# A causal attention and spiking feed-forward block on eight cores: the causal mask moved from TensorE into VectorE's maximum

**Profile.** One profiled execution on the slowest core, in us unless ns is written; L12 is line 12 of the kernel. 1 busy time (PEld: TensorE's weight loads), 2 busy tenths in 40 slices (PEclk: granted clock), 3 DMA queues, 4 the chain that ended last, 5 costly groups with the idle time before them and its releaser, 6 DMA issues.

```text
span 54.0 us, 1219 instructions; the slowest of 8 cores (51.6 to 54.0 us)
## 1 busy us (share of the span) xinstructions
PE 47.7 (88%) x355; PEld 43.1 (80%) x355; DVE 39.5 (73%) x149; ACT 30.8 (57%) x73; POOL 25.0 (46%) x52
## 2 busy tenths in 40 slices
PE   4999965899999999999999999999999999998000
PEld 3675515799998798779999999999999999997000
DVE  0017617999338998959999698399799549999950
ACT  0394777460787599985934767766462972820000
POOL 5505280981499100044006496953057395793300
PEclk9999999965599999999999999999999999999985
DMA  0494986100000000000000000000000000003341
GB/s 0 126 267 113 255 171 245 39 0 0 0 12 0 6 6 0 0 0 0 0 0 0 0 12 0 0 6 0 0 0 0 12 0 0 0 0 100 94 144 50
DMA packets 3110, 2.24 MB, mean 41 GB/s; under 512 B 288, under 2 KB 2848, under 8 KB 3104
## 3 DMA queue, kind: packets, MB, share of 16 engines
q1 hardware_dynamic: 2672, 1.77, 12.6%
q10 hardware_dynamic: 432, 0.39, 2.4%
HBM read 1.64 MB, written 0.52 MB: 40 GB/s over the span
## 4 chain that ended last, share of the span: by engine, by line
PE 69%; DVE 11%; DMA 6%; POOL 5%; issue 4%; ACT 1%; DVEq 0%; POOLq 0%
PE psum L427 15%; PE psum L459 10%; PE psum L257 10%; PE psum L259 9%; PE psum L258 9%; PE psum L417 7%; DVE spikes L896 6%; DMA x_in<-x 6%; PE psum L390 5%; DVE stats L793 2%; PE psum L434 2%; POOL rstd L1035 1%; POOL key_l L1058 1%; POOL rstd L1029 1%; PE psum L372 1%
## 5 line engine op out<-in xcount | busy, mean ns | idle before, releaser
L896 DVE SCALAR_TENSOR_TENSOR spikes<-psum,spikes 128x128 f32<-128x128 f32 x40 | 8.9, 284 | 1.6 <-PE psum L459 1.3
L427 PE MATMUL psum<-values,probs_t 128*128 128x128 f32 x72 | 9.2, 276 | 0.0
L427 PEld LDWEIGHTS psum<-values,probs_t 128*128 128x128 f32 x72 | 8.6, 192 | 0.0
L459 PE MATMUL psum<-wproj_sb,act 128*128 128x128 f32 x64 | 7.6, 275 | 0.0
L459 PEld LDWEIGHTS psum<-wproj_sb,act 128*128 128x128 f32 x64 | 7.4, 192 | 0.0
L651 ACT ACTIVATE relu<-psum 128x512 f32<-128x512 f32 x8 | 4.6, 598 | 3.1 <-PE psum L259 2.9
L793 DVE BATCH_NORM_STATS2 stats<-x_in 128x6 f32<-128x128 f32 x8 | 1.9, 282 | 5.2 <-DMA x_in<-x 5.2
L257 PE MATMUL psum<-h_h,wfc_h 128*128 128x256 f32 x16 | 4.9, 304 | 0.0
L417 PE MATMUL psum<-ident,probs 128*128 128x128 f32 x36 | 4.8, 273 | 0.0
L257 PE MATMUL psum<-key_h,q_h 128*128 128x384 f32 (+4 forms) x12 | 4.7, 390 | 0.0
L259 PE MATMUL psum<-h_h,wfc_l 128*128 128x256 f32 x16 | 4.5, 282 | 0.0
(11 more groups left out here) (127 smaller groups left out, 121.9 us busy)
## 6 DMA issues: line engine op xcount, KB each, us to landing
x_in<-x SPq DMA_DIRECT2D x4, 128.0 KB, 5.0
out<-y_out SPq DMA_DIRECT2D x8, 64.0 KB, 1.6
wfc_sb<-w_fc_t SPq DMA_DIRECT2D x1, 256.0 KB, 6.6
wproj_sb<-w_proj_t SPq DMA_DIRECT2D x1, 256.0 KB, 6.8
mod_b_sb<-w_mod_b SPq DMA_DIRECT2D x1, 192.0 KB, 6.5
qk_sb<-w_qk ACTq DMA_DIRECT2D x1, 129.5 KB, 2.9
mod_a_sb<-w_mod_a ACTq DMA_DIRECT2D x1, 128.0 KB, 3.6
gate_v_sb<-w_gate_v ACTq DMA_DIRECT2D x1, 128.0 KB, 6.8
```

The source lines that it names most:

```text
L427: last = mm(dst[:, 0:D], probs_t[t][:, k, :], values[:, k, :], start=k == 0, stop=k == t)
L459: last = mm(dst[:, i * P:(i + 1) * P], act2[c][:, j, own], wproj_sb[:, j, :], start=j == 0, stop=j == NF - 1)
L896: v.scalar_tensor_tensor(spikes[:, own, :], src, thetas[n], spikes[:, own, :], ALU.is_gt, ALU.add)\
```

**Timings so far.**

- time, median of 3 runs: 54.88 us (54.55 to 55.95)
- profiled execution, span of the slowest core (core 2): 54.0 us
- spans of the eight cores: 51.6 to 54.0 us
- PE busy: 47.7 us (88%)
- PE weight loads: 43.1 us (80%)
- DVE busy: 39.5 us (73%)
- ACT busy: 30.8 us (57%)
- POOL busy: 25.0 us (46%)
- share of the chain that ended last: PE 69%, DVE 11%, DMA 6%, POOL 5%, issue 4%

**Computes.**

```python
# x (8, 1024, 128), Wq/Wk/Wv (128, 128), W_fc (512, 128), W_proj (128, 512), c (8, 128), wmod (128, 768), all float32
mod = (silu(c) @ wmod).reshape(8, 6, 1, -1)
sa, ca, ga, sb, cb, gb = (mod[:, n] for n in range(6))
ga = (2 * (ga >= 0) - 1) * maximum(abs(ga), 0.25)      # gb likewise
h = layernorm(x) * (1 + ca) + sa
q, k, v = h @ Wq.T + bq, h @ Wk.T + bk, h @ Wv.T + bv
attn = where(causal, -inf, q @ k.T) / sqrt(128)
x = x + ga * (softmax(attn) @ v)
h = layernorm(x) * (1 + cb) + sb
y = square(relu(h @ W_fc.T)) @ W_proj.T
# five steps: mem = 0.9 * mem + y - (mem > 1); a spike where the new mem > 1
x = x + gb * (sum of the spikes / 5)
```

**Patch.** The mask is no longer added by a bf16 product into the scores' bank. GpSimd makes one float32 mask of 128x1024 (zero, with a triangle in its last 128 columns), and VectorE's `tensor_tensor_reduce` reads the scores from PSUM and the mask from SBUF, adds them, multiplies by -1, writes the negated masked scores to SBUF (`logits`) and keeps the row minimum of them. The exponential reads `logits` with a scale of -1, and a score bank is free once the maximum has been taken. The separate semaphore of the begun count is merged into another. One square on VectorE that read PSUM reads SBUF instead. The orders of all engines' lists, and the banks in `STEPS`, are new.

```diff
-        ident16 = sb("ident16", [P, P], BF16)
-        mask16 = sb("mask16", [P, P], BF16)
+        mask = sb("mask", [P, T])
...
+        logits = [sb(f"logits{t}", [P, (t + 1) * P]) for t in range(NT)]
...
-    SQUARE_FROM_BANK = [(1, 1)]
+    SQUARE_FROM_BANK = []
...
                 if kind == "S":
-                    return [(soft_step[i], 2)]
+                    return [(soft_step[i], 1)]
...
                 if t < BLOCKS:
                     n = max(keys, PAIR)
-                    three(dst[:, 0:n], q_h[:, own], q_l[:, own], key_h[:, 0:n], key_l[:, 0:n], stop=False)
-                    mm(dst[:, own], ident16[:, :], mask16[:, :], start=False, stop=True).then_inc(step_done, 1)
+                    three(dst[:, 0:n], q_h[:, own], q_l[:, own], key_h[:, 0:n], key_l[:, 0:n]).then_inc(step_done, 1)
                 else:
                     half = keys // 2
                     halves = score_halves(t)
                     for i in range(2):
                         part = slice(i * half, (i + 1) * half)
-                        three(halves[:, i, :], q_h[:, own], q_l[:, own], key_h[:, part], key_l[:, part], stop=i == 0)
-                    mm(halves[:, 1, half - P:half], ident16[:, :], mask16[:, :], start=False, stop=True)\
-                        .then_inc(step_done, 1)
+                        last = three(halves[:, i, :], q_h[:, own], q_l[:, own], key_h[:, part], key_l[:, part])
+                    last.then_inc(step_done, 1)
...
             t1(0)
+            q_bias_column()
+            gate_a_rows()
             keep_busy(1)
-            gate_a_rows()
-            q_bias_column()
+            t1(1)
             bias_rows()
-            t1(1)
             modulation_b()
             query(0)
+            value_rows(1)
+            value_rows(0)
             gate_b_rows()
-            value_rows(0)
             t1(2)
-            value_rows(1)
+            score(0)
             query(1)
+            score(1)
+            value_rows(2)
             t1(3)
-            value_rows(2)
-            score(1)
-            score(0)
             query(2)
...
             def exponential(t):
                 act.wait_ge(soft_step[t], 1)
-                if t < BLOCKS:
-                    fn(probs[t][:, :], bank("S", t)[:, 0:(t + 1) * P], ACT.Exp, bias=neg_max[:, t:t + 1],
-                       accum_out=row_sum[:, t:t + 1]).then_inc(soft_step[t], 1)
-                else:
-                    fn(probs[t][:, :].rearrange("p (h n) -> p h n", h=2), score_halves(t), ACT.Exp, bias=neg_max[:, t:t + 1],
-                       accum_out=row_sum[:, t:t + 1]).then_inc(soft_step[t], 1)
+                fn(probs[t][:, :], logits[t][:, :], ACT.Exp, bias=neg_max[:, t:t + 1], scale=-1.0,
+                   accum_out=row_sum[:, t:t + 1]).then_inc(soft_step[t], 1)
...
             def maximum(t):
+
+                dve.wait_ge(const_step, 5)
                 dve.wait_ge(*done("S", t))
+                keys = (t + 1) * P
+                masked, allowed = logits[t][:, :], mask[:, T - keys:T]
                 if t < BLOCKS:
-                    v.reduce_max(neg_max[:, t:t + 1], bank("S", t)[:, 0:(t + 1) * P], AX.X, negate=True)\
-                        .then_inc(soft_step[t], 1)
+                    score = bank("S", t)[:, 0:keys]
                 else:
-                    v.reduce_max(neg_max[:, t:t + 1], score_halves(t), AX.XY, negate=True).then_inc(soft_step[t], 1)
+                    score = score_halves(t)
+                    masked, allowed = (a.rearrange("p (h n) -> p h n", h=2) for a in (masked, allowed))
+                v.tensor_tensor_reduce(out=masked, in0=score, in1=allowed, scale=-1.0, scalar=FAR, op0=ALU.add, op1=ALU.min,
+                                       accum_out=neg_max[:, t:t + 1]).then_inc(soft_step[t], 1)
...
             def constants():
                 g.memset(minus_half[:, :], -0.5).then_inc(const_step, 1)
                 g.memset(ident[:, :], 0.0).then_inc(const_step, 1)
-                g.memset(ident16[:, :], 0.0).then_inc(const_step, 1)
-                g.memset(mask16[:, :], 0.0).then_inc(const_step, 1)
-                pool.wait_ge(const_step, 4)
+                g.memset(mask[:, :], 0.0).then_inc(const_step, 1)
+                pool.wait_ge(const_step, 3)
                 g.affine_select(out=ident[:, :], in_=ident[:, :], compare_op=ALU.not_equal, fill=1.0,
                                 base=0, pattern=[[-1, P]], channel_multiplier=1).then_inc(const_step, 1)
-                g.affine_select(out=ident16[:, :], in_=ident16[:, :], compare_op=ALU.not_equal, fill=1.0,
-                                base=0, pattern=[[-1, P]], channel_multiplier=1).then_inc(const_step, 1)
-                g.affine_select(out=mask16[:, :], in_=mask16[:, :], compare_op=ALU.is_ge, fill=MASKED,
+                g.affine_select(out=mask[:, T - P:T], in_=mask[:, T - P:T], compare_op=ALU.is_ge, fill=MASKED,
                                 base=0, pattern=[[-1, P]], channel_multiplier=1).then_inc(const_step, 1)
...
             deviation1_shifted(0)
             deviation1_shifted(1)
+            key_low_part(0)
             deviation1(2)
-            key_low_part(0)
+            key_low_part(1)
             deviation1(3)
-            key_low_part(1)
             key_low_part(2)
...
```

More of the change, by code:

```diff
@@ L17 @@
 MASKED = -1e38
+FAR = 3e38
 def spike_thresholds():
@@ L201, in build @@
         p_copied = sems("p_copied", len(PT_SLOTS))
-        x1_step, count_begun = sems("x1_step", NT), sems("count_begun", NT)
+        x1_step = sems("x1_step", NT)
         stats2_step, rstd2_ready, z2_ready = sems("stats2_step"), sems("rstd2_ready"), sems("z2_ready")
@@ L229, in load_x, with load_mod_b, load_fc, load_proj @@
                 sp.dma_start(x_in[:, rows(c), :], x_v[:, rows(c), :]).then_inc(x_loaded[c], 16)
+            def load_mod_b():
+                sp.dma_start(mod_b_sb[:, :], w_mod_b).then_inc(mod_b_loaded, 16)
+            def load_fc():
+                sp.dma_start(wfc_sb[:, :], w_fc_t).then_inc(fc_loaded, 16)
+            def load_proj():
+                sp.dma_start(wproj_sb[:, :, :], w_proj_t).then_inc(proj_loaded, 16)
             def store(o):
@@ L238, in _ @@
             load_x(3)
-            sp.dma_start(mod_b_sb[:, :], w_mod_b).then_inc(mod_b_loaded, 16)
-            sp.dma_start(wfc_sb[:, :], w_fc_t).then_inc(fc_loaded, 16)
-            sp.dma_start(wproj_sb[:, :, :], w_proj_t).then_inc(proj_loaded, 16)
+            load_mod_b()
+            load_fc()
+            load_proj()
             store(1)
@@ L244, in _ @@
             store(0)
-            store(3)
             store(5)
             store(4)
+            store(3)
             store(6)
@@ L254, in _, with three @@
             mm = nc.tensor.matmul
-            def three(dst, a_h, a_l, b_h, b_l, stop=True):
+            def three(dst, a_h, a_l, b_h, b_l):
                 mm(dst, a_h, b_h, start=True, stop=False)
                 mm(dst, a_h, b_l, start=False, stop=False)
-                return mm(dst, a_l, b_h, start=False, stop=stop)
+                return mm(dst, a_l, b_h, start=False, stop=True)
             def banks_of(step):
@@ L362, in bias_rows @@
                 pe.wait_ge(bv_wide_ready, 1)
-                pe.wait_ge(const_step, 5)
+                pe.wait_ge(const_step, 4)
                 mm(dst[:, 0:D], shift_wide[:, :], wv_sb, start=True, stop=False)
@@ L376, in query @@
                 dst = claim("Q", c)
-                pe.wait_ge(const_step, 7)
                 pe.wait_ge(m_high, 1)
@@ L468, in _ @@
             t1(0)
+            q_bias_column()
+            gate_a_rows()
             keep_busy(1)
-            gate_a_rows()
-            q_bias_column()
+            t1(1)
             bias_rows()
-            t1(1)
             modulation_b()
             query(0)
+            value_rows(1)
+            value_rows(0)
             gate_b_rows()
-            value_rows(0)
             t1(2)
-            value_rows(1)
+            score(0)
             query(1)
+            score(1)
+            value_rows(2)
             t1(3)
-            value_rows(2)
-            score(1)
-            score(0)
             query(2)
+            score(3)
+            score(2)
             query(3)
-            score(2)
-            score(3)
             score(4)
+            transpose_probs(1, 0)
             score(5)
-            transpose_probs(1, 0)
+            score(6)
+            transpose_probs(0, 0)
             transpose_probs(2, 0)
-            score(6)
             score(7)
-            transpose_probs(0, 0)
-            transpose_probs(5, 1)
[L497 to L504, removed]
+            attend(2)
+            transpose_probs(3, 0)
+            transpose_probs(6, 0)
+            transpose_probs(4, 0)
+            transpose_probs(4, 1)
+            transpose_probs(5, 0)
+            attend(0)
+            attend(1)
+            transpose_probs(6, 1)
+            attend(3)
+            transpose_probs(5, 1)
+            value_rows(3)
```

(185 more changed lines are left out.)

**Outcome.** The kernel now needs 2.6% more time.

The changed kernel took 56.03 us (median of 4, 55.86 to 57.11), the kernel before 54.72 us beside it. The ratio is 1.0265, 95% interval 1.0166 to 1.0363: slower by 2.65%. The forecast was 54.1 us.

A forecast was written before the change was run, and what follows sets the result against it. The prediction took TensorE to bound the kernel where the change acts. From 54.88 us it subtracted 0.56 us for mask products and 0.2 us for the new order, giving 54.1 us, between 52.6 and 55.3.

The forecast's parts named there:

- the new order: At the start: query bias ahead of the gate product, low part of first keys ahead of a GpSimd power; gains 0.2 us.
- The mask products: On TensorE's chain, one per score tile: eight products of 0.07 us removed, a gain of 0.56 us.
- a tail that moves along with what is ahead of it: After the last down projection, which ends at 47.99 us: VectorE thresholds and the last store; no term of its own.
- the constants: On GpSimd: two fills and one selection fewer, over long before the scores; no gain counted.
- The fused maximum and the exponential: Softmax: fused instruction equal to the reduction, at most some 0.05 us more each; exponential stays about 1.11 us for 1024 columns.
- The strongest way to the other side: Softmax: half-rate fused instruction adds about 5 us to VectorE, half reaching the end: 56.8 us; slower by over 2% had 0.09.
- The clock: The spread: slowest core at 0.952 took 54.0 us; if the new start keeps every clock up, 2 us more go.

**Why the prediction was wrong.**

**The main cause.** The kernel became 2.65% slower because of its new order and banks, not because of the mask. With the mask part alone, in the old order, it took 0.9977 of the time of before (0.9931 to 1.0023), and with the whole change 1.0265: the order costs the difference, some 1.6 us. (One square that now reads SBUF and a merged semaphore came with the order and are counted in it.) The forecast gave the new order a gain of 0.2 us. That step failed, in sign and in size. It looked at two moves and took the rest of a rewritten schedule for neutral. The first move puts the query bias ahead of the gate product, because that product waited 1.04 us for its weights; but this was on core 2, core 5 waited 0.57 us, and the other six cores did not wait. The second puts the low part of the first keys ahead of a GpSimd power, and it is where the loss begins: the first query product started no earlier (10.76 us in place of 10.57 us, medians), while the power, which gives the third chunk's reciprocal deviation, ended 0.55 us behind the start of that product in place of 0.8 to 1.2 us ahead of it. From the first query product on, the chain of before lay on TensorE without a break, so an order had little to win there.

**Where the 1.6 us went.** In medians over the eight cores, against the kernel with the mask part alone: 1.15 us between the first query product and the third chunk of the feed-forward part (25.72 against 24.57 us), 0.55 us between the third and the last chunk (3.99 against 3.44 us). In the first stretch TensorE waited for the third chunk's normalised rows at the start of the attention part, and twice more before 17.6 us (core 4). VectorE made those rows late, for two reasons that overlap. GpSimd finished the reciprocal deviation of the third chunk only after its low part of the keys; by this the transposes of these rows already come some 0.6 us later (1.68 us behind the first query product in place of 1.10 us, on four cores of three runs, on which VectorE sat idle for that deviation). On most cores VectorE was also held up beside GpSimd's low parts, with 0.82 us in place of 0.29 us for the value weight and 0.61 us in place of 0.17 us for a variance, and the transposes came at 1.92 us. With the new start alone put into the old kernel, the whole first stretch took 26.34 us, 1.77 us more than with the old start, and the kernel took 1.0364 of the time of before. So the start costs. By place, 0.70 of the 1.15 us fall between the first and the third query product (4.29 against 3.59 us for the same ten steps), and the old start put back into the changed kernel took 3.62 us there; 0.45 us fall behind it. How those divide between the attention order and what the start hands on isn't settled: two runs that put the old start back had waits for banks of their own, of 0.4 to 0.6 us each, and won 0.6% at most. The 0.55 us is settled as a whole: with the old lists and banks behind the attention part the stretch took 3.44 us again; the ratio went from 1.0204 to 1.0133, within its interval. It isn't one wait: with only the order of two rectifications swapped, VectorE's two last normalisations took 0.73 us in place of 1.48 us, and TensorE then waited for ScalarE at a shared bank, with the stretch still at 3.99 us.

**The mask products** were rightly priced. Eight times 0.07 us, 0.56 us, was forecast, and in the old order VectorE's end came about 0.5 us earlier than before. But this too was only a gain in the time once something behind it was changed: the end of VectorE isn't the end of the kernel. With the mask part alone the issue of one store on SyncE took 1.46 us in place of 0.43 us on a core, and the last 1.98 us of the span became 2.37 us. With the last two stores issued by ScalarE, the mask part took 0.9887 of the time of before (0.9837 to 0.9936). The forecast left the end out, as a tail that moves along with what is ahead of it. In the kernel before the last store went out 0.03 us after its data on every core, so such a move had nothing to give there; no run tried it. The forecast also let the constants lose two fills without the new mask's own fill of 1024 columns, 0.95 us on GpSimd, which was over at 1.9 us, long before the first scores.

**The fused maximum and the exponential** were rightly sized, the first partly by luck. The instruction over 1024 scores took 1.23 us, and 0.08 us for reading the accumulator, against 1.20 us for the reduction, and the exponential from SBUF 1.14 us against 1.11 us from PSUM. The forecast had read this off another two-source instruction, 0.47 us for 256 columns, as the same per column as 1.20 us for 1024; it is not (1.8 against 1.2 ns), and so it was no evidence for an equal rate. At the same 256 columns the reduction took 0.42 us and the fused instruction 0.41 us. The strongest way to the other side, a fused instruction at half the rate, did not come (its price of 56.8 us is also 0.2 us more than 54.1 us and half of 5 us make); the kernel was slower in a way that the forecast had not named.

**The clock** was no part of it. The forecast put the spread on one core with a mean granted clock of 0.952 that took 2 us more. In the profile after, no core was below 0.977; that core took 53.9 us at a clock of 1.000, after 54.0 us, and each of the other seven took 1.3 to 2.3 us more than before. Nor was there much to win from it: other executions of the kernel before had no core over 52.3 us and took 54.2 us, so the 54.88 us that the forecast started from held at most 0.7 us of such a loss, and not 2 us.

**What to carry to other kernels.**

When the profile shows the bounding engine without a break, price a change of order by what can break it: for each step of that engine, which other engine's list gives its input, and what stands ahead of that in the list. A change that comes as two, one in the arithmetic and one in the schedule, is to be judged as two; here the first changed the time by 0.2% as it stood and by 1.1% with the last two stores moved, and the second cost 2.9%. And follow a gain to the last store: if several stores are issued by one engine behind one another, an idle engine for the last of them can be worth as much as the gain.

**What the runs showed of the hardware.**

**A VectorE instruction beside GpSimd.** The product that forms the value weight has both inputs in SBUF. On core 4 it took 0.29 us before, where GpSimd's power over two columns began 0.17 us behind it, and 0.82 us after, where GpSimd's subtraction over 256 columns began 0.05 us ahead of it, at 9.83 us. A variance of two columns that takes 0.17 us took 0.61 us where such a subtraction had begun 0.13 us ahead of it, and ended 0.02 us behind it. One normalisation of 128x128 took 1.09 us of the chain beside GpSimd's square, and 0.73 us did for two of them where that square came later. The Trainium skill, page "SBUF — State Buffer", section "Who interferes with whom", says that a VectorE instruction with two SBUF inputs, or one in a two-port mode such as `tensor_scalar` can enter, and a GpSimd instruction that reads SBUF shut each other out of a shared port pair for the whole instruction, and that the one issued first wins. These durations agree with that rule: VectorE waited out the GpSimd instruction that had begun ahead of it.

**A long store issue.** An issue of 0.43 us took 1.46 us with the mask part alone (core 4), and 0.62 us in the kernel after. On the pages of these kernels the instruction queue q14 has four packets in the span, and three in the kernel before:

```profile
q14 instruction: 4, 0.03, 0.4%
```

(the mask part alone, core 4; `q14 instruction: 3, 0.02, 0.1%` before). VectorE has the eight reads of the accumulator more in both. The packet records show where the added packet lies. In the kernel before no packet of this queue falls into the last 16 us of the span. With the mask part alone one falls among the last stores; the 1.9 us around the long issue, core 4:

```profile
q1 hardware_dynamic: 254, 0.11, 20.7%
q14 instruction: 1, 0.01, 5.2%
```

Its 5.2% of 16 engines' time are about 1.6 us. By its record it began at 48.09 us, 0.26 us ahead of the long issue, and ended at 49.68 us, 0.13 us ahead of that issue's end; on all eight cores of this kernel the sixth of SyncE's eight store issues ended 0.12 to 0.13 us behind such a packet, whether the issue took 0.43 us or 1.50 us. So the load of instructions and the held-up issue go together; that the one causes the other fits, but no run took the load away. That the held-up queue cost the time is shown.
